# Two-layer attention and expert kernel: the second attention's context keys and values as two 64-row halves, and a new order of its products

## What was changed

In half steps whose `h` is a context attention, the context's 64 features are put on both halves of the partitions: two contexts are transposed together, so that the wanted one lands on rows 64 to 127, and the second transposition puts it on rows 0 to 63. The weights and the scales are loaded twice for this. Keys and values are then made by products on rows 0 to 63 that write one PSUM bank and products on rows 64 to 127 that write another, in turns, and both banks are copied by one ScalarE instruction for the keys and one for the values. They are made after the column scores, and the values no longer come at the half step's end. The query projection of that half step moves to where the keys' was, ahead of the maxima's transposition; for self attentions the keys' projection moves ahead of it too. In all half steps the fp32 column products come in one run and the bf16 ones behind them, and the wait for `nm3T` stands between. On ScalarE the exponential's table load and small warming instruction move ahead of the copy of `nm3T`. Left out below are the count of loads and one cleared buffer.

```diff
@@ -71,7 +71,8 @@
 
 
         xres = sb("xres", [P, NB, P])
-        ctx_sb = sb("ctx_sb", [CTX, NB, LAT])
+        ctx_all = sb("ctx_all", [CTX, NB + 1, LAT])
+        ctx_sb = ctx_all[:, 1:NB + 1, :]
         pover = sb("pover", [P, NB, E1])
         big = sb("big", [P, 12288])
         w1T0 = big[:, 0:4096].rearrange("p (e f) -> p e f", e=E0)
@@ -135,6 +136,7 @@
         crs = sb("crs", [CTX, NB])
         yT = sb("yT", [P, P])
         cT = yT[0:LAT, 0:CTX]
+        c2T = yT[:, 0:CTX]
         denT = sb("denT", [P, 512])
         yb = sb("yb", [P, 2, P])
         tmp = sb("tmp", [P, P])
@@ -228,7 +230,9 @@
 
         core = ctx.enter_context(nc.psum_tensor("core", [P, 4, 512], F32))
         bank = [core[:, i, :] for i in range(4)]
-        bank += [ctx.enter_context(nc.psum_tensor(f"bank{i}", [P, 512], F32)) for i in range(4, 8)]
+        pair = ctx.enter_context(nc.psum_tensor("pair", [P, 2, 512], F32))
+        bank += [pair[:, i, :] for i in range(2)]
+        bank += [ctx.enter_context(nc.psum_tensor(f"bank{i}", [P, 512], F32)) for i in range(6, 8)]
         obank, dbank = bank[4], bank[5]
         m0, m1 = bank[6], bank[7]
...
@@ -434,6 +438,8 @@
                                ("li3", li3), ("b2c", b2c)):
                     rows = LAT if (a == 1 and n in ("wk", "wv")) else P
                     sp.dma_start(dst[a][0:rows, :], t[f"{n}{a}"]).then_inc(s_load, 16)
+                    if rows == LAT:
+                        sp.dma_start(dst[a][LAT:P, :], t[f"{n}{a}"]).then_inc(s_load, 16)
 
             def load_vectors(a):
...
@@ -838,22 +846,37 @@
             def score_columns(u):
 
                 s, T = u.slot, u.T
-                pe.wait_ge(s_nmT, u.l(1, 1))
                 for c in range(4):
                     for g in range(NG):
                         r = slice(32 * g, 32 * g + 32)
                         mm(core[0:T, g, c * P:(c + 1) * P], kT2[r, s, c * T:(c + 1) * T],
                            qT[r, s, c * P:(c + 1) * P], start=(c == 0), stop=False,
                            skip_group_check=True)
+                pe.wait_ge(s_nmT, u.l(1, 1))
+                for c in range(4):
                     for g in range(NG):
                         r = slice(32 * g, 32 * g + 32)
                         last = mm(core[0:T, g, c * P:(c + 1) * P], pickb[r, c, 0:T], nm3T[r, :],
                                   start=False, stop=(c == 3), skip_group_check=True)
                 last.then_inc(s_scoreT, 1)
 
+            def context_products(h):
+
+                for c in range(2):
+                    for q, b in enumerate((obank, dbank)):
+                        r = slice(LAT * q, LAT * q + LAT)
+                        last = mm(b[:, c * CTX:(c + 1) * CTX],
+                                  wk[1][r, (2 * q + c) * P:(2 * q + c + 1) * P], c2T[r, :],
+                                  start=True, stop=True)
+                last.then_inc(s_kps, 1)
+                for q, b in enumerate((obank, dbank)):
+                    r = slice(LAT * q, LAT * q + LAT)
+                    last = mm(b[0:CTX, 256:512], c2T[r, :], wv[1][r, 256 * q:256 * q + 256],
+                              start=True, stop=True)
+                last.then_inc(s_vps, 1)
+
             def half_b(at):
                 u, t, t2, t3, t4, t6, h = (at(0), at(-1), at(-2), at(-3), at(-4), at(-6), at(1))
-                y = cT if h and h.a else yT
                 if u:
                     score_rows(u)
                 if t:
@@ -863,6 +886,7 @@
                 if t:
                     if u:
                         pe.wait_ge(s_q, u.n(1, 1))
+                        pe.wait_ge(s_k, u.n(1, 1))
                     values_b(t)
                 if t2:
                     pe.wait_ge(s_xo, t2.l(1, 1))
@@ -875,6 +899,8 @@
                     pe.wait_ge(s_z, h.n(1, 1))
                     last = tr(m0[:, 0:P], zS[:, :], ident)
                     if h.a:
+                        tr(m0[:, P:P + CTX], ctx_all[:, h.batch:h.batch + 2, :].rearrange("p b c -> p (b c)"),
+                           ident[0:CTX, 0:CTX])
                         last = tr(m0[0:LAT, P:P + CTX], ctx_sb[:, h.batch, :], ident[0:CTX, 0:CTX])
                     last.then_inc(s_ht, 1)
                 if t3:
@@ -889,24 +915,28 @@
                     router_counts(t6, m1[:, 256:384], E1)
                 if h:
                     pe.wait_ge(s_zT, h.n(1, 1))
+                    if t:
+                        pe.wait_ge(s_denT, t.l(1, 1))
+                    if h.a:
+                        project(h, dbank, wq[1], zT[:, :], TOK, s_qps)
+                    else:
+                        project(h, dbank, wk[0], yT[:, :], TOK, s_kps)
                 if u:
                     pe.wait_ge(s_nm, u.l(1, 1))
                     mm(m0[:, 0:P], nm_up, identb[:, :], start=True, stop=True).then_inc(s_nmt, 1)
-                if h:
-                    if t:
-                        pe.wait_ge(s_denT, t.l(1, 1))
-                    project(h, dbank, wk[h.a][0:h.rk, :], y[:, :], h.T, s_kps)
                 if t2:
                     pe.wait_ge(s_z3, t2.l(1, 1))
-                    if u:
-                        pe.wait_ge(s_nmT, u.l(1, 1))
                     tr(m0[:, 384:512], z3[:, :], ident).then_inc(s_z3t, 1)
                 if u:
                     score_columns(u)
                 if h:
                     if t:
                         pe.wait_ge(s_oTb, t.l(1, 1))
-                    project(h, obank, wq[h.a], zT[:, :], TOK, s_qps)
+                    if h.a:
+                        pe.wait_ge(s_q, h.n(1, 1))
+                        context_products(h)
+                    else:
+                        project(h, obank, wq[0], zT[:, :], TOK, s_qps)
                 if t4 and t4.a:
                     pe.wait_ge(s_lg, t4.gb(1, 1))
                 if t6 and t6.a:
@@ -927,10 +957,9 @@
                         last = mm(m0[:, 0:P], oT[:, t.slot, g * P:(g + 1) * P],
                                   li1[t.a][:, g * P:(g + 1) * P], start=(g == 0), stop=(g == 3))
                     last.then_inc(s_li1, 1)
-                if h:
+                if h and not h.a:
                     pe.wait_ge(s_k, h.n(1, 1))
-                    mm(dbank[0:h.T, :], y[:, :], wv[h.a][0:h.rk, :], start=True, stop=True)\
-                        .then_inc(s_vps, 1)
+                    mm(dbank[:, :], yT[:, :], wv[0][:, :], start=True, stop=True).then_inc(s_vps, 1)
 
             pipeline_b(pe, half_b)
 
@@ -1078,8 +1107,8 @@
                 if positive(n := h.l(1, 0)):
                     act.wait_ge(s_vps, n)
                 if h.a:
-                    af(cT[:, :], m0[0:LAT, P:P + CTX], ACT.Identity,
-                       bias=cols[0:LAT, 1, 3:4], scale=cols[0:LAT, 1, 2:3])
+                    af(c2T[:, :], m0[:, P:P + CTX], ACT.Identity,
+                       bias=cols[:, 1, 3:4], scale=cols[:, 1, 2:3])
                 else:
                     af(yT[:, :], m0[:, 0:P], ACT.Identity, bias=cols[:, 0, 3:4], scale=cols[:, 0, 2:3])
                 af(zT[:, :], m0[:, 0:P], ACT.Identity, bias=cols[:, h.a, 1:2], scale=cols[:, h.a, 0:1])\
@@ -1095,24 +1124,34 @@
                 if h:
                     inputs_b(h)
                 if u:
+                    af(e_warm[:, :], neghalf[:, :], ACT.Exp)
                     act.wait_ge(s_nmt, u.l(1, 1))
+                    if t2:
+                        act.wait_ge(s_z3t, t2.l(1, 1))
                     af(nm3T[:, :], m0[:, 0:P], ACT.Copy).then_inc(s_nmT, 1)
-                if h:
+                if h and h.a:
+                    act.wait_ge(s_qps, h.n(1, 1))
+                    af(qT[:, h.slot, :], dbank[:, :], ACT.Copy).then_inc(s_q, 1)
+                if h and not h.a:
                     act.wait_ge(s_kps, h.l(1, 1))
-                    af(kT2[:, h.slot, 0:4 * h.T], dbank[:, 0:4 * h.T], ACT.Copy).then_inc(s_k, 1)
+                    af(kT2[:, h.slot, :], dbank[:, :], ACT.Copy).then_inc(s_k, 1)
                 if t2:
                     act.wait_ge(s_z3t, t2.l(1, 1))
                     af(z3T[:, :], m0[:, 384:512], ACT.Identity, bias=cols[:, t2.a, 5:6], scale=cols[:, t2.a, 4:5])\
                         .then_inc(s_z3T, 1)
                 if u:
-                    af(e_warm[:, :], neghalf[:, :], ACT.Exp)
                     act.wait_ge(s_scoreT, u.l(1, 1))
                     if positive(n := u.l(1, 0)):
                         act.wait_ge(s_val, n)
                     for k in range(2):
                         af(pTb[0:u.T, 2 * k:2 * k + 2, :], core[0:u.T, 2 * k:2 * k + 2, :], ACT.Exp,
                            scale=SCALE).then_inc(s_pexp, 1)
-                if h:
+                if h and h.a:
+                    act.wait_ge(s_kps, h.l(1, 1))
+                    act.wait_ge(s_vps, h.l(1, 1))
+                    af(kT2[:, h.slot, 0:4 * CTX].rearrange("p (q w) -> p q w", q=2), pair[:, :, 0:2 * CTX],
+                       ACT.Copy).then_inc(s_k, 1)
+                if h and not h.a:
```

(11 more changed lines are left out.)

## The computation

```python
def _mha(x, y, ...):
    xn = _ln(x, ...)
    yn = _ln(y, ...)
    q = jnp.einsum('bsc,hcd->bhsd', xn, wq)
    k = jnp.einsum('btc,hcd->bhtd', yn, wk)
    v = jnp.einsum('btc,hcd->bhtd', yn, wv)
    a = jax.nn.softmax(jnp.einsum('bhsd,bhtd->bhst', q, k) * D ** (-0.5), axis=-1)
    if causal:
        a = a * mask
    o = jnp.einsum('bhst,bhtd->bhsd', a, v)
    o = o.transpose(0, 2, 1, 3).reshape(...)
    x_out = x + o @ li1_w + li1_b
    h = jax.nn.gelu(_ln(x_out, ...) @ li2_w + li2_b, approximate=False)
    return x_out + h @ li3_w + li3_b
...
x = x + _mha(x, x, <weights a1>, causal=True)
x = _ln(x, ln2_g, ln2_b)
return x + _mha(x, ee, <weights a2>, causal=False)      # ee: the context
```

## Baseline

| What | Value |
|---|---|
| time, median of three runs | 2458.78 us |
| the profiled execution's span | 2463.6 us |
| TensorE matmuls (PE), busy | 2215.4 us, 90% |
| VectorE (DVE), busy | 1767.3 us, 72% |
| ScalarE (ACT), busy | 1633.3 us, 66% |
| GpSimd (POOL), busy | 1538.9 us, 62% |
| softmax exponential, line 1113 | 256 x 1011 ns |
| table load ahead of it, line 1108 | 124 x 1283 ns |
| table load ahead of the gelu, line 1130 | 128 x 1283 ns |

### Profiler output for the unedited kernel

How to read it: one execution, slowest core, us unless ns; L and a number is a source line. 1 busy time by engine, 2 the same in 40 slices (tenths; PEclk the granted TensorE clock), 3 DMA queues, 4 the chain that set the end, 5 groups by cost and what they waited for, 6 DMA issues and landing times. The chain is left out here.

```text
span 2463.6 us, 92470 instructions
## 1 busy us (share of the span) xinstructions
PE 2215.4 (90%) x34600; PEld 1834.5 (74%) x34600; DVE 1767.3 (72%) x6038; ACT 1633.3 (66%) x3410; POOL 1538.9 (62%) x2510
## 2 busy tenths in 40 slices
PE   6999899985986999999999999999999999985555
PEld 4777677764885788888888888888888888873433
DVE  4777678764673677777778777777787778764568
ACT  4556556642553688888888888888888888873210
POOL 1545455552453567777777777777777777764556
PEclk9999999997997999999999999999999999995975
DMA  7243623212220011100000000000000000000248
GB/s 151 70 87 75 64 72 80 54 28 53 62 56 9 5 33 64 49 13 12 8 10 8 8 7 6 8 7 7 6 7 6 7 5 7 4 3 18 70 146 240
DMA packets 147879, 99.91 MB, mean 41 GB/s; under 512 B 47690, under 2 KB 129646, under 8 KB 147054
## 3 DMA queue, kind: packets, MB, share of 16 engines
q1 hardware_dynamic: 130798, 78.24, 13.6%
q0 software_dynamic: 16640, 15.76, 2.2%
HBM read 51.59 MB, written 56.80 MB: 44 GB/s over the span
## 5 line engine op out<-in xcount | busy, mean ns | idle before, releaser
L1739 DVE TENSOR_REDUCE rdx<-core 128x16 f32<-128x1920 f32 (+1 forms) x128 | 284.7, 2224 | 154.3 <-PE core L811 154.0
L1274 POOL DMA_INDIRECT xs_d<-xpay,dest x256 | 268.2, 1048 | 187.3 <-DVE st_x L1643 106.0
L1113 ACT ACTIVATE kbd<-core 128x1024 f32<-128x1024 f32 (+1 forms) x256 | 245.8, 1011 | 8.2 <-PE core L850 8.2
L811 PEld LDWEIGHTS core<-pTm,qT 32*128 32x128 f32 x4096 | 125.8, 186 | 98.1 <-ACT qT L1117 94.3
L845 PE MATMUL core<-qT,pTm 32*128 32x128 f32 (+1 forms) x4096 | 194.6, 306 | 0.4 <-ACT nm3T L1099 0.4
L1176 POOL TENSOR_SCALAR st_h<-st_h 128x1 f32<-128x1 f32 x192 | 45.3, 236 | 220.2 <-DVE st_h L1373 163.9
L845 PEld LDWEIGHTS core<-qT,pTm 32*128 32x128 f32 (+1 forms) x4096 | 162.0, 186 | 19.3 <-issue 10.9
L1130 ACT ACT_TABLE_LOAD x128 | 164.2, 1283 | 2.3
L1108 ACT ACT_TABLE_LOAD x124 | 159.1, 1283 | 2.2
L1428 DVE TENSOR_REDUCE rdx<-core 128x8 f32<-128x960 f32 x128 | 142.2, 1152 | 23.2 <-PE core L646 22.7
L797 PE MATMUL bank<-zT,wq 128*128 128x128 f32 x1024 | 150.0, 290 | 0.5 <-DVE oT L1666 0.5
(11 more groups left out here) (247 smaller groups left out, 6954.1 us busy)
## 6 DMA issues: line engine op xcount, KB each, us to landing
c_d<-zeros SPq DMA_DIRECT2D x64, 256.0 KB
big<-c_d SPq DMA_DIRECT2D x64, 256.0 KB
big<-in_w SPq DMA_DIRECT2D x3, 2048.0 KB, 8.5
qT<-xs_d SPq DMA_DIRECT2D x72, 64.0 KB
vS<-xs_d SPq DMA_DIRECT2D x64, 65.0 KB, 1.9
xs_d<-zeros SPq DMA_DIRECT2D x8, 512.0 KB
yb<-y_d SPq DMA_DIRECT2D x64, 64.0 KB
xs_d<-xpay,dest POOLq DMA_INDIRECT x256, 2.3
```

Of the source, the lines that this page charges most:

```text
L811: last = mm(core[:, g, c * T:(c + 1) * T], qT[r, s, c * P:(c + 1) * P], kT2[r, s, c * T:(c + 1) * T], start=True, stop=True)
L1113: af(pTb[0:u.T, 2 * k:2 * k + 2, :], core[0:u.T, 2 * k:2 * k + 2, :], ACT.Exp, scale=SCALE).then_inc(s_pexp, 1)
L1274: g_.indirect_dma_start(out=xs1_d, out_offset=bass.IndirectOffsetOnAxis(ap=dest[:, v.bs, k:k + 1], axis=0), in_=xpay[:, v.bs, k, :], in_of ...
L1739: v_.tensor_reduce(nm_part[0], core[:, :, 0:4 * T].rearrange("p g (c t) -> p g c t", c=4), AX.X, ALU.max, negate=True).then_inc(s_part, 1)
```

## Timing with the edit

The edit saved 0.68% of the run time.

The changed kernel took 2442.84 us (median of 20 runs) against 2459.01 us (20 runs) for the kernel before: a ratio of 0.9932, with an interval of 0.9916 to 0.9948. It is faster by 16 us, about a quarter of the 61 us that were forecast, and lies outside the stated range. Single runs of one kernel spread by 23 to 26 us. The stretch from the first row scores of the attention stage to the last, read from the profiled execution of each, is steadier: it went from 1449.7 to 1436.2 us.

The account below looks back on a forecast made before the run. The prediction took TensorE to bound the stage. It summed 1.0 us per context and 0.1 us per self half step, 64 of each, to 70 us, took off 10 us, and forecast 2398 us, range 2370 to 2438 us.

Parts of the forecast that it names:

- TensorE bounds the stage before: Stage where the change acts: TensorE busy 199.98 of 200 us, so less TensorE work shortens half steps until another engine binds.
- The two 64-row halves overlap and halve the products: Context half step: key projection (about 1.1 us) and value product (1.04 us) halve, about 1.05 us less; wider transposition adds 0.15.
- Grouping fp32 and bf16 gives 0.1 us in each half step: Column scores, 1.48 us against 1.17 us for equal fp32 row-score work: grouping gives back about 0.1 us per half step.
- The earlier table load lets the exponential follow the scores, so the later copy of the keys does not hold up TensorE: ScalarE: the exponential follows the scores at once, as the key copy behind it needs; next row scores wait for that copy.
- 1.0 us for each context half step and 0.1 us for each self half step, 70 us in all: Saving on the path: 1.0 us per context and 0.1 us per self half step, 64 of each, 70 us in all.
- 10 us are taken off for the little room on ScalarE and on the normalisation chain: 10 us off the saving: ScalarE at 84% and the VectorE-GpSimd chain have little room at 10.1 us per half step.

## Looking back

### Why the prediction was wrong

The main cause: once TensorE had less to do, GpSimd's queue set the stage, and it had almost no room. In the changed kernel GpSimd's instructions, in their fixed order, fill 20.36 us of each pair of half steps (one that prepares a context attention, one that prepares a self attention; medians here and below). Then VectorE, which waits for the last of them, makes the row addresses that GpSimd's next scatter needs, and 1.74 us pass until that scatter starts. That is a loop of 22.10 us, and the pair measured 22.09 us. In the kernel before, TensorE needed 22.25 us for a pair, only about 0.25 us more than GpSimd's loop did. The change cut TensorE's need to about 20.9 us, but the pair fell only to 22.09 us. With one left out of the four scatters by which GpSimd writes each token tile's rows to their experts, the changed kernel's pair fell to 20.90 us, its stage from 1436.2 to 1362.3 us, and it took 2354.54 us; with the same scatter left out of the kernel before, the pair stayed at 22.25 us.

The steps of the prediction, one by one:

- *TensorE bounds the stage before.* This was right. It was busy 199.98 of 200 us, and leaving out one of GpSimd's scatters changed the pair by nothing.
- *The two 64-row halves overlap and halve the products.* This was right. Keys went from 1.08 to 0.54 us and values from 1.04 to 0.53 us, start to start. The Trainium skill, page "TensorEngine Tiling (Array Packing)", section "Theoretical Speedup", gives up to 2x for a dimension of at most 64; the trace agrees with the full factor of two.
- *Grouping fp32 and bf16 gives 0.1 us in each half step.* The direction was right and the size low: in the context half step the column scores went from 1.48 to 1.33 us. With the grouping alone the pair lost 0.17 us and not twice 0.15, as TensorE's weight load already waited for GpSimd in 32 of 36 pairs.
- *The earlier table load lets the exponential follow the scores, so the later copy of the keys does not hold up TensorE.* Nothing contradicts it: the context half step took 10.05 us in the changed kernel and also with a scatter left out, where TensorE was busy throughout. It was not tried by itself.
- *1.0 us for each context half step and 0.1 us for each self half step, 70 us in all.* As what TensorE saves this was too small by a fifth: 22.25 less 20.90 is 1.35 us a pair, and with a scatter left out on both sides the stage lost 86.1 us (1448.4 to 1362.3).
- *10 us are taken off for the little room on ScalarE and on the normalisation chain.* This step failed. The chain through VectorE and GpSimd was named, but its cost was a guess beside busy shares and was not read from the timeline. It measured about 1.2 us a pair (22.09 less 20.90), 73.9 us over the stage, in place of 10 us. The other engine named, ScalarE, was not the limit: it reached 178.58 of 200 us in the run with a scatter left out, and TensorE still had no wait.

How the gain was lost is seen half step by half step. The context half step took 10.05 us instead of 11.24, so it saved 1.19 us where 1.0 was forecast. GpSimd cannot follow: two scatters of about 1.1 us each stand in its queue ahead of the reciprocal deviation that VectorE needs next, and two causal masks of 1.1 us each ahead of the normalised rows that TensorE transposes. TensorE therefore waits in the self half step, for the mask and then for the rows, and that half step grew from 11.00 to 12.04 us.

The profile before had this in it. GpSimd's busy time, 150 of 200 us, looks like a quarter to spare. But its instructions stand in a fixed order with short gaps between them, which the busy time does not count: over 57 pairs of the kernel before, the queue took 20.51 us in the median, of which 16.86 were busy. In the pair whose rows are shown it ran for 20.59 us with no gap over 0.51 us, and its single long wait, 1.74 us, was for a VectorE result that itself waited for GpSimd. The Trainium skill, page "Perfetto Trace Analysis", section "Identifying the Most-Contended Engine", takes the occupancy (busy share) of Vector, Scalar and GPSIMD as a fair measure of how close one is to the roofline, the most that an engine can do. Here the measurement differs: after the change GpSimd at 151 of 200 us set the time, while ScalarE at 169 did not.

The two parts of the change are not needed together for what was gained. With the regrouped columns alone the kernel took 2438.86 us (0.994 of the kernel before), and with all but the regrouping 2436.23 us (0.9937), against 0.9932 for the whole. Each part alone brings the pair to the loop of about 22 us. All but the regrouping reaches 21.97 us and not 22.09. That is the difference of one scatter on GpSimd, 0.97 us there and 1.10 us in the whole change; what lengthens it stays open.

### What to carry to other kernels

Before a gain on the busiest engine is summed up, follow every other in-order engine through one period of the steady state, and write down its longest wait and what that wait hangs on. If the wait hangs on the engine's own earlier result, the engine has no room beyond its other, shorter waits (here about 0.25 us in a pair of 22.25), whatever its busy share says, and the saving ends at the length of that loop. A part that brings no gain alone, such as a scatter less (1.3 us of the stage in the kernel before), can be worth 74 us once another part has moved the bound.

### What the runs showed of the hardware

A scatter of 128 rows by an indirect DMA occupied GpSimd for 1.06 to 1.10 us, and 0.3 to 0.4 us stood ahead of three of the four in a pair. One of the four, which follows right behind another, took 0.97 us in the kernel before and without the regrouping, and 1.09 to 1.10 us in the changed kernel and with the regrouping alone; why was not tried. From the start of the one to the start of the other 1.39 us passed. From the end of VectorE's `dest` (the row addresses) to the start of the scatter that needs it 0.82 us passed, before the change and after it. What fills this time was not tried.
